# Pair products of two samples in one matmul, other signals to GpSimd, last stores on two queues

**Profiler page.** One profiled execution on the slowest core, in us unless ns is written; L12 is line 12 of the kernel. 1 busy time (PEld: TensorE's weight loads), 2 busy tenths in 40 slices (PEclk: granted clock), 3 DMA queues, 4 the chain that ended last, 5 costly groups with the idle time before them and its releaser, 6 DMA issues.

```text
span 389.4 us, 12503 instructions
## 1 busy us (share of the span) xinstructions
PE 347.7 (89%) x5636; PEld 285.7 (73%) x5636; DVE 206.5 (53%) x88; ACT 165.8 (43%) x297; POOL 252.1 (65%) x270
## 2 busy tenths in 40 slices
PE   0577688999999999999999999999999999789777
PEld 0566587777877787777777787778777888777566
DVE  3987969690649328670859055941858053501000
ACT  1354516542465327532664345531844246433122
POOL 5386447777777777677767667777677677773300
PEclk9998999999999999999999999999999999999888
DMA  5999932455227532635235612643254523622300
GB/s 158 236 230 255 259 92 61 162 133 180 57 65 224 156 97 62 200 93 168 62 125 166 178 51 58 223 128 116 59 183 117 167 53 95 201 74 86 89 6 5
DMA packets 33543, 49.97 MB, mean 128 GB/s; under 512 B 20634, under 2 KB 23165, under 8 KB 32596
## 3 DMA queue, kind: packets, MB, share of 16 engines
q1 hardware_dynamic: 24458, 32.18, 28.4%
q0 software_dynamic: 8512, 16.95, 16.6%
q10 hardware_dynamic: 522, 0.07, 0.1%
HBM read 38.67 MB, written 10.49 MB: 126 GB/s over the span
## 4 chain that ended last, share of the span: by engine, by line
PE 63%; DVE 20%; DMA 7%; issue 4%; ACT 3%; POOL 2%; SPq 1%; ACTq 0%; DVEq 0%
PE turn_ps L443 21%; DVE onehot L707 19%; PE gram_ps L481 13%; PE mlp_ps L511 12%; PE mlp_ps L526 7%; PE turn_ps L435 5%; DMA work<-tbl 4%; PE mlp_ps L497 3%; PE mlp_ps L536 2%; POOL rows L405 2%; DMA third<-tbl 2%; ACT feat L586 1%; DVE parts L746 1%; ACT parts L679 1%; ACT work L639 1%
## 5 line engine op out<-in xcount | busy, mean ns | idle before, releaser
L405 POOL DMA_INDIRECT rows<-tbl,idx x256 | 245.7, 960 | 104.3 <-issue 51.5
L443 PE MATMUL turn_ps<-onehot,parts 125*128 125x512 f32 (+1 forms) x800 | 168.1, 363 | 14.1 <-DVE parts L746 5.4
L707 DVE TENSOR_TENSOR onehot<-ids,rows_at 125x4096 fp32r<-125x4096 int32 (+1 forms) x39 | 160.0, 4142 | 9.4 <-PE turn_ps L443 3.5
L443 PEld LDWEIGHTS turn_ps<-onehot,parts 125*128 125x128 f32 x800 | 130.2, 196 | 38.1 <-issue 12.6
L740 DVE COPY gram<-gram_ps 128x432 f32<-128x432 f32 x32 | 19.3, 607 | 137.5 <-PE gram_ps L481 137.5
L586 ACT ACTIVATE feat<-turn_ps 128x512 f32<-128x512 f32 (+2 forms) x80 | 76.1, 999 | 13.0 <-PE turn_ps L435 12.1
L481 PEld LDWEIGHTS gram_ps<-feat 128*27 128x27 f32 x4096 | 44.8, 104 | 20.4 <-issue 13.7
L481 PE MATMUL gram_ps<-feat 128*27 128x27 f32 x4096 | 54.1, 193 | 4.5 <-issue 1.4
L435 PE MATMUL turn_ps<-const,rows 128*128 128x128 f32 x272 | 41.1, 276 | 16.3 <-DMA rows<-tbl,idx 15.3
L619 ACT ACTIVATE feat<-turn_ps 128x128 f32<-128x128 f32 x70 | 22.8, 434 | 66.1 <-PE turn_ps L443 65.5
L435 PEld LDWEIGHTS turn_ps<-const,rows 128*128 128x128 f32 x272 | 32.7, 142 | 24.2 <-issue 14.8
(11 more groups left out here) (22 smaller groups left out, 93.5 us busy)
## 6 DMA issues: line engine op xcount, KB each, us to landing
ids<-idx_cols SPq DMA_DIRECT2D x7, 1024.0 KB
scratch<-gram SPq DMA_DIRECT2D x7, 864.0 KB, 3.8
rows<-tbl,idx POOLq DMA_INDIRECT x256
work<-tbl SPq DMA_DIRECT2D x7, 448.0 KB
scratch<-gram SPq DMA_DIRECT2D x7, 416.0 KB, 4.9
pairs<-scratch SPq DMA_DIRECT2D x84, 29.2 KB
ids<-idx_cols SPq DMA_DIRECT2D x7, 256.0 KB
third<-tbl SPq DMA_DIRECT2D x3, 448.0 KB
```

What stands on the lines that cost most here:

```text
L405: pool.indirect_dma_start(rows[t][:, j, :], None, tables[TABLE_AT[j - 1]], bass.IndirectOffsetOnAxis(ap=idx[t][:, j - 1:j], axis=0)).then_ ...
L443: pe.matmul(bank, parts[:, x, m, c, :], moving[:, c, :], start=(c == 0 and m == 0), stop=(c == VC - 1 and m == SPLIT - 1)))
L707: dve.tensor_tensor(onehot_of, ids_of.rearrange("p (o n) -> p o n", o=1).to_broadcast((VP, VC, n)), rows_at[0:VP, :].rearrange("p (c o) -> ...
```

**Timings so far.**

| | before |
|---|---|
| time, median of 3 runs | 386.57 us |
| profiled execution, its time | 391.8 us |
| profiled execution, its span | 389.4 us |
| TensorE busy | 347.7 us (89%) |
| VectorE busy | 206.5 us (53%) |
| GpSimd busy | 252.1 us (65%) |
| product matmuls busy (L481) | 54.1 us, 4096 passes |
| product copies busy (L740) | 19.3 us, 32 copies |
| mean granted TensorE clock | 0.978 |

**Reference program.**

```python
e = jnp.stack([tbl_0[ids[:, 0]], ..., tbl_25[ids[:, 25]]], axis=1)
all_emb = jnp.concatenate([bottom[:, None, :], e], axis=1)      # [2048, 27, 128]
gram = jnp.einsum('bfd,bgd->bfg', all_emb, all_emb)
z = gram[:, TRIU_I, TRIU_J]                                      # [2048, 351]
h = jnp.concatenate([z, bottom], axis=1)
h = jnp.maximum(h @ W_top1 + b_top1, 0.0)                        # 479 -> 512
h = jnp.maximum(h @ W_top2 + b_top2, 0.0)                        # 512 -> 256
y = h @ W_top3
```

**Patch.** Each product matmul takes two samples (54 columns against 54), so that of its four 27 by 27 corners two are used; the samples sit at partitions 0, 27, 64 and 91. A tile has four units of 8 products per group in place of two of 16, two units to a part; the copies are 64 in place of 32. A store is now made for each sample. The table of signals has none inside the products and fewer in the steps around them. For the last two tiles GpSimd stores samples 2 and 3 and SyncE samples 0 and 1. Some buffers share memory that had their own, and two copies and loads change places in their queue.

```diff
-UQ = 16
+UQ = 8
 UNITS = Q // UQ
+PARTS = 2
-FP = 32
+TWO = 2 * NF
...
-STORES = 2 * 16
-
-SIGNALS = {("pick", 0): (0, 4, 9, 13), ("pairs", 1, 0): (16,), ("pairs", 1, 1): (34,), ("pick", 1): (0, 6, 11),
-           ("rows", 0, 2): (2,), ("pick", 2): (4, 9, 14), ("pick", 3): (2, 7, 13), ("pick", 4): (1, 6, 12),
-           ("dense", 0): (1,), ("rows", 1, 0): (0,), ("dense", 1): (2, 4, 7), ("pairs", 0, 0): (26,),
-           ("pairs", 0, 1): (30, 62), ("rows", 1, 1): (0,), ("dense", 2): (1, 4, 6), ("dense", 3): (0,)}
+STORES = 2 * S * 16
+
+SIGNALS = {("pick", 0): (12,), ("rows", 0, 1): (0,), ("pick", 1): (1, 5, 8, 12), ("rows", 0, 2): (0,),
+           ("pick", 2): (1, 5, 9, 13), ("rows", 0, 3): (1,), ("pick", 3): (2, 5, 9, 13),
+           ("pick", 4): (0, 4, 7, 11, 14), ("dense", 0): (1,), ("rows", 1, 0): (0,), ("dense", 1): (0,),
+           ("rows", 1, 1): (0, 1), ("dense", 2): (0, 2, 4, 6), ("rows", 1, 3): (0,), ("dense", 3): (0,)}
...
+        def store_samples(eng, samples, gram_of, scratch_of, stored):
+
+            for s in samples:
+                at = s % 2 * NF
+                own = slice(s // 2 * 64 + at, s // 2 * 64 + at + NF)
+                eng.dma_start(scratch_of[s, 0:NF, 0:NF, :], gram_of[own, at:at + NF, :]).then_inc(stored, 16)
+                eng.dma_start(scratch_of[s, 0:NF, NF:GW, :], gram_of[own, at:at + K, :]).then_inc(stored, 16)
+
+        def store_last(eng, t, samples, stored):
+
+            eng.wait_ge(unit_out, UNITS * (TB * (BLOCKS - 1) + t + 1))
+            store_samples(eng, samples, gram_last[:, t, :, :], scratch_last[t], stored)
...
             for t in range(TB):
-                store_gram(TB * (BLOCKS - 1) + t + 1, gram_last[:, t, :, :], scratch_last[t])
+                store_last(sp, t, (0, 1), gram_stored)
                 load_last_pairs(sp, "sp", t)
...
             for t in range(TB):
+                store_last(pool, t, (2, 3), pool_stored)
                 load_last_pairs(pool, "pool", t)
...
-            def gram_unit(b, t, part):
+            def gram_part(b, t, part):
...
-                wait(pe, unit_out, UNITS * T + part - 1)
-                for r in range(UQ):
-                    for s in range(S):
-                        one = feat[t][:, part * UQ + r, s, :]
-                        last = pe.matmul(gram_ps[s * FP:s * FP + NF, part % 2, r * NF:(r + 1) * NF], one, one,
-                                         start=(r == 0), stop=True, skip_group_check=True)
-                        if 0 < T < TILES - 1:
-                            signal(None, ("pairs", t, part), S * r + s, last)
-                last.then_inc(unit_done, 1)
+                for n in range(UNITS // PARTS):
+                    u = part * UNITS // PARTS + n
+                    wait(pe, unit_out, UNITS * T + u - 1)
+                    for r in range(UQ):
+                        for h in range(2):
+
+                            two = feat[t][:, u * UQ + r, 2 * h:2 * h + 2, :]
+                            last = pe.matmul(gram_ps[h * 64:h * 64 + TWO, u % 2, r * TWO:(r + 1) * TWO], two, two,
+                                             start=(r == 0), stop=True, skip_group_check=True)
+                            if 0 < T < TILES - 1:
+                                signal(None, ("pairs", t, part), 2 * (n * UQ + r) + h, last)
+                    last.then_inc(unit_done, 1)
```

More of the change, by code:

```diff
@@ L210, in tower @@
         work = sb("work", [P, 2 * VC * D])
-        third = sb("third", [VP, VC, D])
         raw = [work[0:VP, n * VC * D:(n + 1) * VC * D].rearrange("p (c d) -> p c d", c=VC) for n in range(RAWS - 1)]
-        raw.append(third[:, :, :])
         idx = [sb(f"idx{t}", [P, R - 1], I32) for t in range(TB)]
@@ L222, in tower @@
         staged = sb("staged", [P, SIDE, TB, P])
-        ids_last = sb("ids_last", [P, 2 * NB], I32)
         ids_next = staged[:, :, :, :].rearrange("p f t n -> p (f t n)").bitcast(I32)
         onehot = [sb(f"onehot{h}", [VP, VC, NB2], F32R) for h in range(HOT)]
-        gram = sb("gram", [P, NF, QB])
-        gram_last = gram[:, :, :].rearrange("p g q -> p (g q)").rearrange("p (t g q) -> p t g q", t=TB, g=NF)
+        gram = sb("gram", [P, TWO, QB])
+        spare = gram[:, :, :].rearrange("p g q -> p (g q)")
+        raw.append(spare[0:VP, 0:VC * D].rearrange("p (c d) -> p c d", c=VC))
+        ids_last = spare[:, VC * D:VC * D + 2 * NB].bitcast(I32)
+        gram_last = gram[:, :, :].rearrange("p g q -> p (g q)").rearrange("p (t g q) -> p t g q", t=TB, g=TWO)
         pairs = sb("pairs", [PC, NC, S, QB])
@@ L235, in tower @@
         y = work[0:1, rest + NB:rest + 2 * NB]
-        scratch = nc.dram_tensor("scratch", (BLOCKS - 1, P, GW, QB), F32, kind="Internal").ap()
-        scratch_last = nc.dram_tensor("scratch_last", (TB, P, GW, Q), F32, kind="Internal").ap()
+        scratch = nc.dram_tensor("scratch", (BLOCKS - 1, S, NF + 1, GW, QB), F32, kind="Internal").ap()
+        scratch_last = nc.dram_tensor("scratch_last", (TB, S, NF + 1, GW, Q), F32, kind="Internal").ap()
         turn_ps = ctx.enter_context(nc.psum_tensor("turn_ps", [P, RING, 4, P], F32))
@@ L264, in tower @@
         gram_stored = sem("gram_stored")
+        pool_stored = sem("pool_stored")
         pairs_in = [sem(f"pairs_in{c}") for c in range(NC)]
@@ L276, in pair_rows_of @@
         def pair_rows_of(scratch_of, c, s):
-            flat = scratch_of[s * FP:(s + 1) * FP, :, :].rearrange("f g q -> (f g) q")
+            flat = scratch_of[s, :, :, :].rearrange("f g q -> (f g) q")
             at = FC * c * (GW + 1) + 1
@@ L284, in hot @@
             return onehot[(PRE + SIDE * odd + g) % HOT]
+        def store_samples(eng, samples, gram_of, scratch_of, stored):
[7 more added lines that the diff above has]
+            store_samples(eng, samples, gram_last[:, t, :, :], scratch_last[t], stored)
         def load_last_pairs(eng, by, t):
-            eng.wait_ge(gram_stored, STORES * (BLOCKS + t))
+            eng.wait_ge(gram_stored, STORES * (BLOCKS - 1) + STORES // 2 * (t + 1))
+            eng.wait_ge(pool_stored, STORES // 2 * (t + 1))
             for c, s in LAST_LOADS[t][by]:
@@ L293, in own_ids @@
         def own_ids(p):
-            return ids_last[:, :] if p == len(OWN) - 1 else ids32[:, p * 2 * NB:(p + 1) * 2 * NB]
+            return ids_last if p == len(OWN) - 1 else ids32[:, p * 2 * NB:(p + 1) * 2 * NB]
         @block.sync
@@ L316, in load_tile, with store_block @@
                 sp.dma_start(rows[t][:, 0, :], bottom[T]).then_inc(bottom_in[t], 16)
[L318 to L322, removed]
+            def store_block(b):
+                sp.wait_ge(unit_out, UNITS * TB * (b + 1))
+                store_samples(sp, range(S), gram, scratch[b], gram_stored)
             def load_pairs(stores, pairs_of, scratch_of, bottoms, loaded):
@@ L330, in load_pairs @@
                         sp.dma_start(pairs_of(c, s), pair_rows_of(scratch_of, c, s)).then_inc(loaded[c], 16)
-            def store_block(b):
-                store_gram(TB * (b + 1), gram[:, :, :], scratch[b])
             def load_block(b):
@@ L376, in block @@
             def block(b):
+                load_late_ids(b)
                 store_block(b - 1)
-                load_late_ids(b)
                 load_block(b - 1)
@@ L385, in _ @@
                 block(b)
+            load_late_ids(BLOCKS - 1)
             store_block(BLOCKS - 2)
-            load_late_ids(BLOCKS - 1)
             load_block(BLOCKS - 2)
             for t in range(TB):
-                store_gram(TB * (BLOCKS - 1) + t + 1, gram_last[:, t, :, :], scratch_last[t])
+                store_last(sp, t, (0, 1), gram_stored)
                 load_last_pairs(sp, "sp", t)
@@ L445, in pick @@
                         if pairs_of and c * SPLIT + m in IN_PICK:
-                            gram_unit(*pairs_of, IN_PICK.index(c * SPLIT + m))
+                            gram_part(*pairs_of, IN_PICK.index(c * SPLIT + m))
                 return last
@@ L518, in dense @@
                             if t is None and 4 * c + j in IN_DENSE:
-                                gram_unit(run + 1, 0, IN_DENSE.index(4 * c + j))
+                                gram_part(run + 1, 0, IN_DENSE.index(4 * c + j))
                 elif layer == 2:
@@ L530, in dense @@
                             if run == BLOCKS - 2 and 4 * j + c in IN_LAST:
-                                gram_unit(BLOCKS - 1, 1, IN_LAST.index(4 * j + c))
+                                gram_part(BLOCKS - 1, 1, IN_LAST.index(4 * j + c))
                         last.then_inc(mlp_done, 1)
@@ L550, in block_steps @@
                     elif kind == "gram":
-                        gram_unit(b - step[0], *step)
+                        gram_part(b - step[0], *step)
                     elif kind == "dense":
@@ L736, in gram_copy @@
                 if t == 0:
-                    wait(dve, gram_stored, STORES // TB * T)
+                    wait(dve, gram_stored, STORES // 2 * T)
                 for u in range(UNITS):
```

(6 more changed lines are left out.)

**Forecast.** The prediction took TensorE to bound the kernel through the middle, with VectorE's comparisons beside it. It summed 386.6 - 6.5 (product parts) + 6.5 (late signals) - 3 (last parts and stores) = 383.6 us, range 374 to 393 us.

**After the run.** New time over old: 1.0176, so slower.

The changed kernel took 394.84 us (median of 10 runs, 393.78 to 396.2) against 388.16 us for the kernel before (10 runs, 385.53 to 391.62): a ratio of 1.0176, 95% interval 1.0141 to 1.0211, so 1.8% slower. Runs with a disturbed clock are left out of such ratios.

The account below looks back on a forecast made before the run.

Parts of the forecast that it names:

- The gain of 0.25 us a product part, 6.5 us ahead of the last block: In TensorE's product parts: less issue idle time and slow-part excess, estimated 0.25 us each over 26 parts, 6.5 us gained.
- TensorE as the bound of the middle blocks: Through the middle, the chain of waits stays on TensorE's picks and matmuls, with three comparisons on VectorE beside them.
- The columns as the new limit of a product part: In the 32 product parts: halved instructions give little alone; column streaming limits 64 passes to 1.46 us, about 1.6 with pipeline.
- The late signals as a loss of 6.5 us: Last block: the new table delays a block's first signal, six gathers then follow it, about 6.5 us later against TensorE.
- the held signal: The first signal of a block, which the new table holds back to near the end of the first pick, 328.5 us.
- the strongest way to the other side: Product parts gain nothing, late signals remain: 386.6 + 6.5 - 1 = 392 us; slower by over 0.5% had chance 0.32.
- Stores on two queues, 2 us: At the kernel's end: stores of fewer bytes on two queues gain 2 us.
- last parts, 1 us: At the kernel's end: its last product parts gain perhaps 1 us.

**Why the prediction was wrong.**

The main cause of the slowdown is the new signal table: it lets GpSimd start the gathers of a block later, so that the last gather starts at 354.27 us in place of 350.13 us and the last block waits for its rows. With the old table put back in the changed kernel the time was 388.55 us, 0.9968 of the kernel before; with the new table alone in the kernel before it was 393.67 us, 1.0158; with the new table and every gather allowed five signals sooner it was 388.31 us, 0.9989. The change as a whole measured 1.0176. The forecast was 383.6 us, with a range up to 393 us; the time was 394.84 us.

**The gain of 0.25 us a product part, 6.5 us ahead of the last block, is the step that failed.** It counted on part of 15.0 us in which the engine stood before the products for nothing but issue, and on the excess of slow parts over a clean one. Of the 15.0 us the matmuls stood for 1.4 us; 13.7 us were idle time of the weight loads, which run beside the matmuls. The total fell to 7.5 us, but a mean part went from 1.77 to 1.74 us, 0.03 us each, under 1 us for 26 parts. The slow parts before were paid for by faster ones (1.46 to 2.13 us in the middle blocks), which one pair of parts did not show; a mean over all parts, there in the trace, would have.

**TensorE as the bound of the middle blocks, held.** The forecast was that TensorE, with VectorE's comparisons beside it, sets the pace there. From the first product part of the second block to that of the last it is 255.28 us after and 255.52 us before (second trace of that kernel): half as many product instructions and twice as many copies moved TensorE by 0.24 us over six blocks. The copies added 19.4 us to VectorE's busy time and nothing to the pace.

**The columns as the new limit of a product part: in keeping with the trace, but the size was too small.** The forecast was about 1.6 us a part after, from 0.84 ns a column of an f32 matmul and two column groups side by side. It is 1.74 us: 27.2 ns for each of 64 passes. A typical part before took as long (14 of 24 between 1.70 and 1.79 us), 13.6 ns for each of 128 passes. That is 0.50 ns a column both times. But the one-sample parts varied and went down to 1.23 us before, while no two-sample part of the changed kernel was under 1.74 us; so at its best the form with four groups was the faster one. That the columns streamed set the 1.74 us, and not the 64 weight loads beside them, is not shown. The Trainium skill, page "TensorEngine Tiling (Array Packing)", section "Theoretical Speedup", gives up to 4 times for a dimension of 32 or less and up to 2 times for 64 or less. By that rule, as an estimate, the two-group form could need twice as long; this trace doesn't show that, with 1.74 us against 1.77 us on average and against 1.23 us at the fastest.

**The late signals as a loss of 6.5 us, right in kind, too large in size.** The forecast was that six gathers would fall behind the held signal. Held against a second trace of the kernel before, which like that of the changed kernel ran at full clock from 358 us on, the gathers are between four and five behind TensorE, the last one starts 4.14 us later, and the stretch of the last block up to the end of its last wait for gathered rows grew by 5.2 us. The forecast had the last pick wait for the gathers; in that trace of before the pick waits for a comparison (2.23 us), and the transposes of gathered rows behind it wait for the rows (2.90 us). Since nothing offset it, the loss came through whole. The forecast named this case as the strongest way to the other side, at 392 us. That the medians differ by 6.7 us, close to 6.5 us, is in part chance.

**Stores on two queues, 2 us, and last parts, 1 us: neither came.** From the end of the last wait for gathered rows to the end of the program it is 40.0 us after and 39.3 us before. The last wait for stored pairs is ended by loads that ScalarE issues once the tile before is through its layers: at 379.78 us after, 374.95 us before. The other two queues had issued theirs long before (SyncE from 374.99 us after, 367.74 us before), so the stores lay off the path. They were not faster either: from the end of the last product part to SyncE's first load it is 5.2 us after and 3.7 us before. The last two parts took 1.81 us each after, 1.58 and 1.65 us before.

What stays open: the medians differ by 6.7 us (by the interval 5.5 to 8.2), the traces by 4.9 us, or by 5.6 us counted from the first product part of the second block. The profiled execution of the changed kernel took 392.68 us, faster than every one of its timed runs. In six traces, three of either form of the products, that part starts anywhere from 65.90 to 69.75 us, so two executions can differ by microseconds ahead of it; what makes them differ was not tested.

**What to carry to other kernels.**

When one engine paces another by counted signals, a table with as many signals as before can still cost time: ask how far the paced engine has come at the start of the last block, where no later work covers a lag, and move the phase before the places. Before idle time of a line is priced as a gain, see whether the matmuls or their weight loads stood idle, and take the mean of all stretches of that line in the trace: here 1.4 of 15.0 us were the matmuls'. Look at the granted clock of the tail in both traces before two spans are compared.

**What the runs showed of the hardware.**

Product parts of one sample a matmul varied in length, those of two samples did not. Over 24 parts of the middle blocks the one-sample parts took 1.46 to 2.13 us in the kernel before and 1.20 to 2.12 us with the new table alone in it; the two-sample parts took 1.74 or 1.75 us, whether or not signals stood among them (old table put back: 1.74 us). With no signals inside the products the one-sample parts were shorter on average, 1.68 us against 1.77 us. That the signals cost this is not shown: the second part in a pick fell from 1.68 to 1.39 us and the second in a dense layer from 1.84 to 1.68 us, but the first in a pick stayed at 1.84 us against 1.86 us, and the first in a dense layer rose from 1.71 to 1.81 us. Nor did the shorter parts speed up the blocks of that run, whose gathers were held: from the first product part of the second block to that of the last it is 256.61 us, against 255.52 us.

TensorE's clock fell around the waits for gathers. In the window with the wait of 3.06 us in the changed kernel it was granted 0.72 of full speed, and 0.71 in the next, means over time at 1.2 and at 2.4 GHz, and the 16 matmuls of a pick behind that wait took 3.76 us in place of 2.14 us (windows of TensorE: start:end, us, busy us and matmuls, granted clock as a share of full speed, DMA share, GB/s):

```profile
328.00:334.00 6.00, 4.57 (x39) 1.00 0.55 174
334.00:340.00 6.00, 2.94 (x17) 0.72 0.40 117
340.00:346.00 6.00, 6.00 (x34) 0.71 0.36 85
```

A wait of 2.23 us for a comparison at 336.6 us in the second trace of the kernel before left the clock at 1.00 in the 12 us around it; with one of 2.05 us at the same place in the first trace those 12 us had 0.86. So how much a wait costs in clock can differ between executions of one kernel.
